# A graph network kernel: the column places of TensorE's tiles as packed words

**Profiler page.** One profiled execution on the slowest core, in us unless ns is written; L12 is line 12 of the kernel. 1 busy time (PEld: TensorE's weight loads), 2 busy tenths in 40 slices (PEclk: granted clock), 3 DMA queues, 4 the chain that ended last, 5 costly groups with the idle time before them and its releaser, 6 DMA issues. The chain is left out here.

```text
span 2561.2 us, 40804 instructions
## 1 busy us (share of the span) xinstructions
PE 1849.0 (72%) x12305; PEld 1344.4 (52%) x12306; DVE 1532.4 (60%) x2196; ACT 356.5 (14%) x869; POOL 1405.4 (55%) x1527
## 2 busy tenths in 40 slices
PE   1457776677777777667644778877888888876898
PEld 1345555555555555555523555555655565555565
DVE  6767877877877777777552455545455545541343
ACT  2012112112112112112100000000000000000110
POOL 6666665666666566554066566666566565664000
PEclk7578778878777788878766878878899888986999
DMA  4223222222222222322111111112222122222264
GB/s 129 62 64 80 68 70 75 68 67 74 68 67 67 76 70 65 77 68 59 33 52 49 48 50 50 50 47 70 79 72 81 52 83 59 65 73 70 81 231 144
DMA packets 194039, 186.57 MB, mean 73 GB/s; under 512 B 109132, under 2 KB 166973, under 8 KB 193946
## 3 DMA queue, kind: packets, MB, share of 16 engines
q0 software_dynamic: 45760, 93.81, 13.5%
q1 hardware_dynamic: 140134, 87.49, 12.1%
q10 hardware_dynamic: 8052, 4.04, 0.5%
HBM read 159.75 MB, written 25.47 MB: 72 GB/s over the span
## 5 line engine op out<-in xcount | busy, mean ns | idle before, releaser
L803 POOL DMA_INDIRECT ring<-h_rows,rel_idx x1312 | 1255.9, 957 | 767.1 <-issue 370.1
L974 DVE TENSOR_TENSOR rel_pick<-rel_src_row,dve_bank 128x1664 bf16<-128x1664 int32 (+1 forms) x268 | 486.3, 1815 | 460.9 <-remote 216.7
L1246 PE MATMUL rel_ps_z<-rel_C,ring 128*128 128x56 f32 x3100 | 433.7, 284 | 98.0 <-issue 85.0
L1246 PEld LDWEIGHTS rel_ps_z<-rel_C,ring 128*128 128x128 f32 x3100 | 428.6, 207 | 128.9 <-issue 113.5
L1189 PE MATMUL rel_ps_p<-rel_h_parts,rel_pick 128*128 128x384 bf16 x1150 | 294.1, 387 | 30.3 <-issue 29.7
L1176 PE MATMUL rel_ps_p<-rel_h_parts,rel_pick 128*128 128x384 bf16 x1100 | 238.5, 376 | 95.9 <-issue 47.4
L1344 ACT ACTIVATE rel_ZT<-rel_ps_z 128x304 f32 x292 | 114.2, 426 | 1334.2 <-PE rel_ps_z L1246 666.8
L1334 ACT ACTIVATE rel_A<-rel_ps_a 128x500 f32 x292 | 165.4, 603 | 638.8 <-PE rel_ps_a L1133 353.2
L1176 PE MATMUL carried<-rel_h_parts,rel_pick 128*128 128x384 bf16 x1100 | 208.8, 343 | 50.8 <-issue 38.6
L1176 PEld LDWEIGHTS rel_ps_p<-rel_h_parts,rel_pick 128*128 128x128 bf16 x1100 | 116.3, 110 | 207.3 <-issue 133.5
L1094 PE MATMUL rel_ps_a<-zero 128*128 128x500 bf16 x196 | 96.4, 492 | 119.7 <-issue 119.7
(11 more groups left out here) (227 smaller groups left out, 1820.7 us busy)
## 6 DMA issues: line engine op xcount, KB each, us to landing
ring<-h_rows,rel_idx POOLq DMA_INDIRECT x1312
A_slabs<-rel_A SPq DMA_DIRECT2D x25, 800.0 KB
A_slot<-A_slabs SPq DMA_DIRECT2D x25, 800.0 KB, 4.5
early_slot<-A_slabs SPq DMA_DIRECT2D x18, 896.0 KB
rel_types<-edge_types SPq DMA_DIRECT2D x97, 100.0 KB
rel_src_row<-in_src_dram SPq DMA_DIRECT2D x134, 64.0 KB
last_slot<-A_slabs SPq DMA_DIRECT2D x4, 512.0 KB, 5.3
ring<-h_rows,idx_table POOLq DMA_INDIRECT x118
```

Source lines behind the costliest of these rows:

```text
L803: g_.indirect_dma_start(ring[:, s * CHUNK + i, :], None, rows_in, bass.IndirectOffsetOnAxis(ap=idx[which][:, n:n + 1], axis=0)).then_inc(l ...
L974: v.tensor_tensor(pick[:, b0:b0 + n, :], src_row[s][:, :].unsqueeze(1).to_broadcast(shape), node_ids[:, b0:b0 + n].unsqueeze(2).to_broadca ...
L1246: ins = m_.matmul(bank(ps_z[s], NB)[:, :, bass.ds(at[i], TW)], ring[:, first + i, :], C[s][:, i, :, :], start=False, stop=(i == n - 1))
```

**Starting point.**

| | before |
|---|---|
| median of 3 runs | 2573.26 us |
| the profiled execution | 2563.26 us |
| its span | 2561.2 us |
| mean granted TensorE clock, share of full speed | 0.813 |
| PE busy | 1849.0 us (72%) |
| VectorE (DVE) busy | 1532.4 us (60%) |
| GpSimd (POOL) busy | 1405.4 us (55%) |

**Task.**

```python
N_nodes, E, H, R, B = 3125, 100000, 128, 200, 8      # dst is sorted

def rel_layer(h, src, dst, etype, norm, V, comp, loop_w, bias, activation):
    c = comp[etype]                                   # [E, 8]
    m = 0
    for b in range(8):
        m = m + c[:, b, None] * (h @ V[b])[src]
    out = segment_sum(m * norm, dst) + bias + h @ loop_w
    return relu(out) if activation else out

h = relu(layernorm(x))
x = x + rel_layer(rel_layer(h, ..., True), ..., False)
h = relu(layernorm(x))
x = x + gcn(relu(gcn(h, W1, b1)), W2, b2)             # gcn: normalised adjacency with self loops
```

**Patch.** The places of a chunk are packed, as 5-bit or 4-bit fields with a 3-bit edge on top, into three words of `t.pe_row` (two for the chunk's own places, one for those of its second half). PE loads three words in the first layer and two in the second, and takes each place out by a shift and a mask. In the first layer the load for chunk c + 1 stands after chunk c's type products, into the other one of two register sets. In the second layer the load for chunk c stands after the pick for chunk c + 1. `t.half_row` is gone.

```diff
-            v.tensor_copy(t.pe_row[:, :, 0:CHUNK], by_chunk(at_f[:, :]))
...
-            v.tensor_copy(t.half_row[:, :, 0:HALF], half_at[:, :, :])
...
+            fours = at_f.rearrange("p (c h i) -> p c h i", h=2, i=HALF)
+            upper, halves = edges[:, :, :], half_edge[:, :]
+            for i in reversed(range(HALF)):
+                k.link(v.scalar_tensor_tensor(out=words_f[:, :, 0:2], in0=upper, scalar=float(1 << AT_BITS), in1=fours[:, :, :, i], op0=ALU.mult, op1=ALU.add))
+                k.link(v.scalar_tensor_tensor(out=words_f[:, :, 2], in0=halves, scalar=float(1 << HALF_BITS), in1=half_at[:, :, i], op0=ALU.mult, op1=ALU.add))
+                upper, halves = words_f[:, :, 0:2], words_f[:, :, 2]
+            v.tensor_copy(t.pe_row[:, :, 0:3], words_f[:, :, :])
...
+            n_words = 2 if layer else 3
+            regs = [[pe.alloc_register(f"{name}_words{k}_{i}") for i in range(n_words)] for k in range(2)]
...
+            def load_words(into, c):
+                pe.load(into, t.pe_row[0:1, bass.ds(c, 1), 0:n_words].rearrange("p a b -> p (a b)"))
+
+            def positions(words):
+                w = [pe.snap(r, min_val=0, max_val=(1 << 23) - 1) for r in words]
+                field = lambda k, shift, bits, top: ((w[k] >> shift) & ((1 << bits) - 1)).with_bounds(min_val=0, max_val=top)
+                at = [field(i // HALF, AT_BITS * (i % HALF), AT_BITS, HALF_MAX_AT if layer == 0 and i < HALF else MAX_AT) for i in range(CHUNK)]
+                at += [field(h, EDGE_AT, 3, TW - 1) for h in range(2)]
+                if layer == 0:
+                    at += [field(2, HALF_BITS * i, HALF_BITS, HALF_MAX_AT) for i in range(HALF)] + [field(2, HALF_EDGE_AT, 3, TW - 1)]
+                return at
+
+            if layer == 0:
+                load_words(regs[0], 0)
...
-                    pe.load(regs, t.pe_row[0:1, bass.ds(c, 1), :].rearrange("p a b -> p (a b)"))
-                    if layer == 0:
-                        pe.load(half_regs, t.half_row[0:1, bass.ds(c, 1), :].rearrange("p a b -> p (a b)"))
-                    limits = [MAX_AT] * CHUNK + [TW - 1] * 2 + [HALF_MAX_AT] * HALF + [TW - 1]
-                    if layer == 0:
-                        limits[0:HALF] = [HALF_MAX_AT] * HALF
-                    at = [pe.snap(r, min_val=0, max_val=limit) for r, limit in zip(regs + half_regs, limits)]
+                    at = positions(regs[j % 2]) if layer == 0 else None
...
+                    if layer == 0 and not (isinstance(c, int) and c == CHUNKS - 1):
+                        load_words(regs[1 - j % 2], c + 1)
                     if layer == 1 and not (isinstance(c, int) and c + 1 >= PICKED):
                         pick_rows(c + 1, 1 - j % 2)
+                    if layer == 1:
+                        load_words(regs[0], c)
+                        at = positions(regs[0])
```

More of the change, by code:

```diff
@@ L68 @@
 HALF_ROW = HALF + 1
+WORDS, AT_BITS, EDGE_AT, HALF_BITS, HALF_EDGE_AT = 4, 5, 20, 4, 16
 PICK_HALVES = ((0, 13), (13, 12))
@@ L151, in prepare @@
         at_f, edge_f, copy_f = sb("at_f", [1, TILES], F32), sb("edge_f", [1, CHUNKS], F32), sb("copy_f", [1, CHUNKS + 2, 2], F32)
+        edges, words_f = sb("edges", [1, CHUNKS, 2], F32), sb("words_f", [1, CHUNKS, 3], F32)
         half_at, half_edge = sb("half_at", [1, CHUNKS, HALF], F32), sb("half_edge", [1, CHUNKS], F32)
@@ L256, in _ @@
             g.memset(wrong[:, :], 0.0).then_inc(consts_set, 1)
-            g.memset(t.pe_row[:, :, :], 0).then_inc(consts_set, 1)
+            g.memset(edges[:, :, :], 0.0).then_inc(consts_set, 1)
             pool.wait_ge(consts_set, 8)
@@ L374, in _ @@
                                    second_lo.unsqueeze(2).to_broadcast([1, CHUNKS, HALF]), ALU.subtract))
-            v.tensor_copy(t.half_row[:, :, 0:HALF], half_at[:, :, :])
             k.link(v.tensor_tensor(half_edge[:, :], second_lo, by_chunk(n0[0:1, :])[:, :, HALF - 1], ALU.subtract))
             k.link(v.tensor_scalar(half_edge[:, :], half_edge[:, :], float(TW - 1), None, ALU.min))
-            v.tensor_copy(t.half_row[:, :, HALF], half_edge[:, :])
             last_n0 = by_chunk(n0[0:1, :])[:, 0:CHUNKS - 1, CHUNK - 1]
@@ L381, in _ @@
             k.link(v.tensor_scalar(edge_f[:, 0:CHUNKS - 1], edge_f[:, 0:CHUNKS - 1], float(TW - 1), None, ALU.min))
-            v.tensor_copy(t.pe_row[:, 0:CHUNKS - 1, CHUNK], edge_f[:, 0:CHUNKS - 1])
-            v.tensor_copy(t.pe_row[:, 1:CHUNKS, CHUNK + 1], edge_f[:, 0:CHUNKS - 1])
+            k.link(v.tensor_copy(edges[:, 0:CHUNKS - 1, 0], edge_f[:, 0:CHUNKS - 1]))
+            k.link(v.tensor_copy(edges[:, 1:CHUNKS, 1], edge_f[:, 0:CHUNKS - 1]))
+            fours = at_f.rearrange("p (c h i) -> p c h i", h=2, i=HALF)
[5 more added lines that the diff above has]
+            v.tensor_copy(t.pe_row[:, :, 0:3], words_f[:, :, :])
             wide = [1, CHUNKS + 2, 2]
@@ L1085, in _ @@
             m_ = nc.tensor
-            regs = [pe.alloc_register(f"{name}_at{i}") for i in range(PE_ROW)]
-            half_regs = [pe.alloc_register(f"{name}_half_at{i}") for i in range(HALF_ROW if layer == 0 else 0)]
-            ends = [[pe.alloc_register(f"{name}_end{k}_at{i}") for i in range(PE_ROW)] for k in range(2 if layer else 0)]
+            n_words = 2 if layer else 3
+            regs = [[pe.alloc_register(f"{name}_words{k}_{i}") for i in range(n_words)] for k in range(2)]
+            ends = [[pe.alloc_register(f"{name}_end{k}_{i}") for i in range(n_words)] for k in range(2 if layer else 0)]
+            def load_words(into, c):
[10 more added lines that the diff above has]
+                load_words(regs[0], 0)
             if layer == 0:
@@ L1208, in group @@
                         for k, r in enumerate(ends):
-                            pe.load(r, t.pe_row[0:1, bass.ds(CHUNKS - 2 + k, 1), :].rearrange("p a b -> p (a b)"))
-                    pe.load(regs, t.pe_row[0:1, bass.ds(c, 1), :].rearrange("p a b -> p (a b)"))
-                    if layer == 0:
-                        pe.load(half_regs, t.half_row[0:1, bass.ds(c, 1), :].rearrange("p a b -> p (a b)"))
-                    limits = [MAX_AT] * CHUNK + [TW - 1] * 2 + [HALF_MAX_AT] * HALF + [TW - 1]
-                    if layer == 0:
-                        limits[0:HALF] = [HALF_MAX_AT] * HALF
-                    at = [pe.snap(r, min_val=0, max_val=limit) for r, limit in zip(regs + half_regs, limits)]
+                            load_words(r, CHUNKS - 2 + k)
+                    at = positions(regs[j % 2]) if layer == 0 else None
                     if layer == 0 and j == 1 and not is_first and not is_last:
@@ L1269, in _ @@
                 q, parity = GROUPS - 1, (GROUPS - 1) % 2
-                places = [[pe.snap(r, min_val=0, max_val=MAX_AT if i < CHUNK else TW - 1) for i, r in enumerate(end)] for end in ends]
+                places = [positions(end) for end in ends]
                 def last_edges(j):
@@ L1953, in program @@
         t.type_id = sb("type_id", [P, 2], F32)
-        t.pe_row, t.copy_at = sb("pe_row", [1, CHUNKS, PE_ROW], I32), sb("copy_at", [1, CHUNKS + 2, 2], I32)
+        t.pe_row, t.copy_at = sb("pe_row", [1, CHUNKS, WORDS], I32), sb("copy_at", [1, CHUNKS + 2, 2], I32)
         t.slow = sb("slow", [1, 1], I32)
@@ L1964, in program @@
         t.key = first_only.enter_context(nc.sbuf_tensor("key_table", [P, TILES], BF16, side="right"))
-        t.half_row = first_only.enter_context(nc.sbuf_tensor("half_row", [1, CHUNKS, HALF_ROW], I32, side="right"))
         t.half_copy_at = first_only.enter_context(nc.sbuf_tensor("half_copy_at", [1, CHUNKS + 2, 4], I32, side="right"))
```

**Estimate beforehand.** The prediction took PE to bound the first layer, idle at chunk heads for register work. From 2573 us it took 130 (first layer) and 20 (second), added 2 for VectorE preparation: about 2425 us, range 2310 to 2570.

**After the run.** New time over old: 1.0138, so slower.

The changed kernel took 2608.94 us (median of 10 runs, 2596.59 to 2618.86) where the kernel before, timed with it, took 2572.69 us: 1.0138 times as long, 95% interval 1.0114 to 1.0162. It is slower by 36 us.

What follows compares the result with a forecast made beforehand.

Steps and rivals of the forecast that it cites:

- That PE idles at the head of each chunk because of its register loads: First layer, chunk head: PE's 2.73 us gap is reading 15 places into registers and copying them; 263 us in all.
- That half of the 2.7 us a chunk comes back, 1.3 us net: First layer, chunk head: half the gap is saved, 1.3 us net, 98 times, 130 us less.
- The half that was held back: First layer: the rest of the 2.7 us gap, left for about 30 register operations a chunk of shifts and masks.
- what four products of 0.61 us don't hide: First-layer slab: four products took 0.61 us, which hides only part of the added shifts and masks.
- That the second layer gains 20 us: Second layer: reads already hide partly behind the pick, and unpacking falls before the edge products; 20 us less.
- The floor by GpSimd and VectorE: GpSimd's 7.5 gathers a chunk take 9.4 us against some 12 now; no more than 2 us a chunk can go.
- The way to the other side: Both layers: shifts and masks take as long as reads, between products; 0.4 us more a chunk, 2650 us; slower 0.13.

**Why the prediction was wrong.**

The prediction was 2425 us, range 2310 to 2570; measured were 2608.94 us, slower by 1.4%.

The main cause of the outcome is the unpacking: a shift and a mask on PE's sequencer in front of nearly every product whose column place depends on data. With all else as in the changed kernel but no shift and no mask, the kernel took 0.983 of the time before; with the mask alone 0.998; with both 1.023, each against the kernel before on the same chip (2599.9 us for the first, 2599.0 us for the others). The unpacking costs 4.0% of the time, about 100 us (103 by the ratios, 94 by the medians), and the shorter and earlier loads give back 1.7%, about 43 us.

- **That PE idles at the head of each chunk because of its register loads** was right. The two loads took 1.75 and 1.24 us by the trace, 234 us of PE's idle time lay inside them and 7 us after the change, and the 263 us of "issue" before the three head products fell to 9 us.

- **That half of the 2.7 us a chunk comes back, 1.3 us net** is the step that failed: idle time at the head was counted as time of the kernel. The half that was held back, 1.4 us a chunk or some 130 us, left room for the unpacking, and that cost about 100 us; it is the gross gain that was not there. With the shorter, earlier loads and nothing to unpack, the whole kernel was 43 us faster, not 263 us, and the steady chunks of the first layer were not faster at all: chunks 16 to 87 took 886.9 us, against 884.9 us on the same chip in the kernel before (with VectorE's degree sum cut, which moved its time by 0.2%). PE's idle time in them fell from 254.5 to 225.1 us, and the same 4700 products took 661.8 us instead of 630.4 us, at a granted clock of 0.76 instead of 0.78. In the whole kernel the edge products' idle time rose from 103.4 to 213.9 us and the wait of the dense products for ScalarE from 1.2 to 40.5 us: much of the idle time moved to the next wait. Which of these waits sets the pace of a steady chunk is not shown.

- **How the unpacking costs its 100 us.** The prediction reckoned with what four products of 0.61 us don't hide. In the trace the register operations start 0.097 us apart, so four slab products took 1.28 us where nothing was queued ahead of them, and 0.52 us behind the dense products, as little as in the kernel before. The Trainium skill (Advanced Engine Details and Errata, Sequencer and Instruction Queues) says that the sequencer carries out a control instruction itself and that other engine instructions can be read and queued meanwhile; the trace agrees: the next product's shift starts 0.02 us after a product has started (905.778 after 905.756 us), and that product runs on for 0.34 us. But a shift, a mask and an address set the products 0.31 us apart, where they came 0.12 us apart before, and PE stood idle at the slab products for 72.3 us of "issue" that the kernel before did not have. The larger part of the slab's loss is not this spacing: of the 124 us by which the 196 groups of four slab products grew from first to last start, some 80 us lie in the 41 groups that hold a register operation of over 0.4 us (96 us, against 16 us for as many groups before); most such operations take some 0.7 us. PE's idle time inside such operations was 1 us without unpacking, 33 us with the mask alone and 88 us with shift and mask, steps of about the size of those in the time (30 and 64 us). Why they take so long stays open.

- **The clock.** In chunks 16 to 87 of the first layer the granted clock fell from 0.80 to 0.74 with the change. The chunk at 884 us of the changed kernel shows how (stretch, its length, busy us and count of PE, PEld, DVE, ACT and POOL, then granted clock, DMA share, GB/s):

```profile
878.00:884.00 6.00, 3.03 (x24) 2.23 (x20) 6.00 (x9) 0.34 (x1) 4.21 (x4) 1.00 0.11 33
884.00:889.00 5.00, 4.21 (x20) 2.23 (x21) 4.86 (x8) 1.20 (x3) 2.59 (x3) 0.68 0.33 84
889.00:892.60 3.60, 3.60 (x28) 2.30 (x26) 2.22 (x3) 0.60 (x1) 1.35 (x3) 0.50 0.24 68
892.60:902.00 9.40, 8.43 (x77) 6.35 (x76) 7.28 (x11) 2.81 (x6) 6.99 (x8) 1.00 0.15 42
```

  PE waited 3.02 us for the picked row, then worked through the slab at the pace of its register operations; the granted clock went from 2.4 to 1.2 GHz (1.00, 0.68, 0.50) and came back behind a stretch in which PE was busy without a break. Some of the idle time that was taken from the head came back in front of an odd chunk's eighth tile (31.7 us of waits for that row in all, against 8.4 us before), and the clock fell behind it as it had done behind the head before: there, after 4.13 us without work, it was 0.60 from 888 to 893 us, though PE was busy throughout. The prediction did not reckon with the clock at all.

- **That the second layer gains 20 us** came true in part: in the two profiled executions it took 14 us less, but 85 of its chunks took 959.9 us against 962.2 us, and 12 of the 14 us come from its last chunks. A load of 0.54 us instead of 1.75 us is paid for by 16 operations a chunk.

- **The floor by GpSimd and VectorE**, 9.4 us a chunk, was not reached: without unpacking a chunk of the first layer took 12.3 us. VectorE's longest operation is not what stands in the way: with its 6.1 us degree sum cut to one block of 25 the changed kernel took the same time within the spread (1.0246 against 1.0231 of the kernel before).

- **The way to the other side** that the prediction named, the sequencer paying for shifts and masks between the products at 0.4 us a chunk in both layers, is near to what happened, with 0.63 us more a chunk in the first layer's steady chunks and none in the second's, 36 us in all where it had 77 us. It was given 13%.

**What to carry to other kernels.**

A register operation in front of a product was free here only where work was queued ahead of it (0.52 us for four slab products behind the dense products, 1.28 us elsewhere); count them per product, at the spacing of the trace, before trading a load for arithmetic, and look for single operations that take many times as long as the rest. A load of many words is dear (1.75 us for ten here, 0.77 us for three) and PE waits for it, but unpacking between short products cost more than the load it saved; if places must be unpacked, the number of operations per product is what to cut (one instead of two took 64 us off). And idle time ahead of one wait is worth only what the next wait leaves: here a head gap of 263 us was worth about 43 us, and nothing in the steady chunks of the layer in which it stood. So test the gain alone, by a run that leaves the price out, before summing the two.

**What the runs showed of the hardware that was not expected.**

- The load of registers grows with the number of words: medians of 0.54 us for two, 0.77 us for three, 1.24 us for five and 1.75 us for ten. The Trainium skill (Runtime: NRT & Kernel Launch, The ~15µs preamble/postamble breakdown) gives about 1.3 us for the register loads from HBM at a launch; the loads here read SBUF inside the kernel, so no run here tests that figure.
- In streams rich in register operations single ones took over 0.4 us, mostly some 0.7 us, instead of 0.036, in bursts: 185 of PE's in the changed kernel's trace, 124 us together (255 and 175 us in its trace on another chip), 3 in the trace of the kernel before, 5 without unpacking, 111 (77 us) with the mask alone. Some stand in the slab (PE idle for 0.57 and 0.76 us at 907 and 908 us of the changed kernel's trace). They go along with the price rising from 0.016 us an operation for the first 24 in a pair of chunks to 0.035 us for the next 19. What holds the sequencer up there stays open, and so does whether they are as many where no profile is taken.
- The ratio of the changed kernel to the kernel before was not the same in both sets of runs: 1.0138 where the kernel before took 2572.69 us, 1.0231 where it took 2599.04 us. Whether that is the chip is not shown.
